# VectorE's and ScalarE's edge passes of a two-layer graph network written out without a loop

## The diff under test

The two loops over the iterations 1 to FULL - 1 (ScalarE) and 1 to FULL - 2 (VectorE) become loops of the Python program that builds the kernel. The iteration number is then a constant: every chunk's instructions stand in the program by themselves, and the counts of all waits, and the offsets into `penalty`, `node_p` and `node_j`, are constants. The order and number of the operations on data are the same. TensorE's, GpSimd's and SyncE's loops stay.

```diff
@@ -796,7 +796,7 @@
                     setup()
                 attr_out(0, 0)
                 step(0)
-                with act.Fori(1, FULL) as i:
+                for i in range(1, FULL):
                     step(i)
                 step(FULL, LEFT, last=True)
 
@@ -1068,7 +1068,7 @@
                 step(0)
                 if layer == 0:
                     dve.memset(feat_t[D:D + 1, :], 1.0).then_inc(ones_made, 1)
-                with dve.Fori(1, FULL - 1) as i:
+                for i in range(1, FULL - 1):
                     step(i)
                 step(FULL - 1, picks_end=True)
                 step(FULL, LEFT, last=True)
```

## The computation

```python
def _egnn_conv(x, src, dst, edge_attr, W_msg, W_edge, W_root, b):
    msg = x[src] @ W_msg + edge_attr @ W_edge
    agg = jax.ops.segment_max(msg, dst, num_segments=x.shape[0])
    agg = jnp.where(jnp.isneginf(agg), 0.0, agg)
    return agg + x @ W_root + b
...
h = jnp.maximum(_layernorm(x, axis=-1), 0.0)
c1 = jax.nn.leaky_relu(_egnn_conv(h, src, dst, edge_attr, W1_msg, W1_edge, W1_root, b1))
c2 = jax.nn.leaky_relu(_egnn_conv(c1, src, dst, edge_attr, W2_msg, W2_edge, W2_root, b2))
return x + c2
```

## The kernel as it stood

| | |
|---|---|
| time, median of 3 (lowest to highest) | 7501.39 us (7501.31 to 7503.46) |
| the profiled execution: time, span | 7504.05 us, 7502.1 us |
| ScalarE busy | 5991.1 us (80%), 59198 instructions |
| VectorE busy | 5442.4 us (73%), 49252 instructions |
| GpSimd busy | 5411.6 us (72%), 5725 instructions |
| TensorE busy | 4326.6 us (58%), 13948 matmuls |
| chain that ended last | VectorE 58%, "issue" 21%, VectorE's queue 14% |
| instruction queue (q14) | 1304 packets, 10.68 MB |

### Its profile

One profiled execution on the slowest core, in us unless ns is written; L12 is line 12 of the kernel. 1 busy time (PEld: TensorE's weight loads), 2 busy tenths in 40 slices (PEclk: granted clock), 3 DMA queues, 4 the chain that ended last, 5 costly groups with the idle time before them and its releaser, 6 DMA issues.

```text
span 7502.1 us, 173950 instructions
## 1 busy us (share of the span) xinstructions
PE 4326.6 (58%) x13948; PEld 2802.3 (37%) x13948; DVE 5442.4 (73%) x49252; ACT 5991.1 (80%) x59198; POOL 5411.6 (72%) x5725
## 2 busy tenths in 40 slices
PE   5666666666666666666755555555555555555554
PEld 4443444444444444444633233333232333333333
DVE  6888888888888888888266666666666666666663
ACT  5888888888888888887388887788888878888880
POOL 5777777777777777777677776777777667776776
PEclk8666666666667666667566666666666666666665
DMA  3333333333333333333233333333333333333333
GB/s 109 102 96 101 103 102 95 102 102 100 96 102 102 98 97 102 100 95 106 78 95 95 93 97 93 97 94 96 95 91 91 100 90 100 91 100 91 91 100 112
DMA packets 434203, 731.39 MB, mean 97 GB/s; under 512 B 264944, under 2 KB 277828, under 8 KB 400884
## 3 DMA queue, kind: packets, MB, share of 16 engines
q1 hardware_dynamic: 241528, 423.22, 17.3%
q0 software_dynamic: 181600, 279.30, 15.2%
q10 hardware_dynamic: 9756, 17.95, 0.8%
HBM read 397.99 MB, written 322.05 MB: 96 GB/s over the span
## 4 chain that ended last, share of the span: by engine, by line
DVE 58%; issue 21%; DVEq 14%; PE 3%; POOL 3%; DMA 1%; POOLq 0%; ACT 0%; SPq 0%; ACTq 0%
DVE pick_t L284 35%; DVE run L1055 18%; DVEq L276 13%; DVE hot L1008 4%; POOL node_in L473 2%; PE bank L600 1%; POOL rows L441 1%; PE bank L603 1%; DVE hot L1004 1%; DMA node_in<-run_rows,end_ids 1%; PE bank L518 1%; DVEq L88 0%; DVE hist L1047 0%; DVE feat_t L1070 0%; DVEq L1071 0%
## 5 line engine op out<-in xcount | busy, mean ns | idle before, releaser
L441 POOL DMA_INDIRECT rows<-msg_table,ids x5471 | 5183.4, 947 | 1946.5 <-issue 1630.3
L284 ACT COPY pick_t<-feat_t 96x1 f32 x58056 | 5636.1, 187 | 659.3 <-issue 634.9
L284 DVE COPY pick_t<-feat_t 96x1 f32 x41656 | 2998.1, 141 | 1190.1 <-issue 1165.9
L600 PE MATMUL bank<-w_blocks,attr_t 128*128 128x384 f32 (+1 forms) x3500 | 1953.7, 651 | 2986.4 <-DVE run L1055 2948.3
L600 PEld LDWEIGHTS bank<-w_blocks,attr_t 128*128 128x128 f32 (+1 forms) x3500 | 804.4, 261 | 3823.7 <-DVE run L1055 3488.5
L1055 DVE SCALAR_TENSOR_TENSOR run<-run,pen,bank 128x96 f32<-128x96 f32 x6250 | 1901.6, 304 | 365.4 <-PE bank L603 239.5
L603 PE MATMUL bank<-rows,ident 128*128 128x384 f32 (+1 forms) x3008 | 1508.4, 592 | 0.0
L603 PEld LDWEIGHTS bank<-rows,ident 128*128 128x128 f32 x3008 | 761.3, 253 | 623.7 <-issue 406.6
L1004 DVE TENSOR_TENSOR hot<-iota_bank,node_p 128x1125 bf16<-128x1125 f32 x375 | 462.4, 1233 | 0.0
L610 PE MATMUL bank<-w_msg,pick_t 96*128 96x96 f32 x1558 | 423.8, 408 | 0.0
L766 ACT COPY attr_t<-turn_a 128x512 f32<-128x512 f32 x250 | 145.0, 580 | 339.1 <-PE turn_a L575 338.4
(11 more groups left out here) (98 smaller groups left out, 1043.3 us busy)
## 6 DMA issues: line engine op xcount, KB each, us to landing
run_rows<-run SPq DMA_DIRECT2D x248, 1200.0 KB
attr<-in_edge_attr SPq DMA_DIRECT2D x250, 400.0 KB
rows<-msg_table,ids POOLq DMA_INDIRECT x5471, 2.4
msg_table<-msg_out ACTq DMA_DIRECT2D x40, 234.4 KB
out<-msg_out ACTq DMA_DIRECT2D x20, 234.4 KB
rows<-in_x SPq DMA_DIRECT2D x20, 210.0 KB
msg_out<-in_x SPq DMA_DIRECT2D x20, 210.0 KB
ids<-in_src SPq DMA_DIRECT2D x250, 12.5 KB
```

Of the source, the lines that this page charges most:

```text
L284: ins = copy(pick_t[:, c, at + n:at + n + 1], feat_bytes[:, bass.ds(address - feat_at, 4)].bitcast(F32))
L441: pool.indirect_dma_start(out=rows[:, c, t * D:(t + 1) * D], out_offset=None, in_=table, in_offset=bass.IndirectOffsetOnAxis(ap=ids[:, c, ...
L600: pe.matmul(to, attr_t[0:n * DE, c, g * P:(g + 1) * P], w_blocks[layer][0:n * DE, 0:n * D], start=True, stop=False)
```

## Expected

The prediction took VectorE to bound layer 1's edge pass and layer 0 to become bound by GpSimd. From 7501.4 us it took 140 (134 restart, 6 constant counts) and 36 (layer 0), giving 7325 us, within 7250 to 7400.

## Measured

The kernel now needs 3.4% less time.

The changed kernel takes 7246.43 us (7243.93 to 7248.29, 4 runs) against 7501.39 us before; the ratio is 0.9659, 95% interval [0.9643, 0.9676]. It is faster by 255 us, 3.4%.

A forecast was written before the change was run, and what follows sets the result against it.

The forecast's parts named there:

- The bottleneck: Edge passes: VectorE sets the pace of layer 1, 87.67 us per iteration; in layer 0 GpSimd stands close behind.
- The restart at the branch: VectorE's loop, layer 1: restart of its instruction stream after the backward branch, 3.35 us removed 40 times, 134 us.
- The constant counts: VectorE's waits: constant counts may save a few tenths of a microsecond more per iteration, 6 us added as an estimate.
- GpSimd's limit: GpSimd's waits for TensorE cap the gain: 40.0 us in layer 0, gaining about 36; 253.5 in layer 1, VectorE's gain fits.
- The strongest rival: Long straight code arrives late, 2.9 us stall once per chunk: about 7965 us; slower had a chance of 0.07 overall.
- the lower bound: GpSimd's waits all gone in both layers, near 7210 us, which the prediction did not expect.

## Afterwards

### Why the prediction was right in direction and too small in size

The cause of the outcome: VectorE's stream of small instructions got shorter. In layer 1, where VectorE sets the pace, its iteration of three chunks fell from 87.77 to 81.43 us. Three quarters of that come from the constant counts, which need no register operations: with straight code and the register operations of the loop kept, the kernel took 7411.2 us (86.15 us per iteration), and without them 7246.4 us. The missing branch gives the other quarter. Of the whole 255 us, 165 came with the constants and the rest with the branch. In layer 0 the end of the pass moved by 31.4 us only, because GpSimd's gathers, 1.25 us each, then stand back to back. In layer 1 the branch gave 60 us and the constants 184 us, and 18 us were lost at its end, where GpSimd was no longer ahead: 226 us, where the forecast had 140.

Point by point:

- **The bottleneck was read rightly.** The prediction had VectorE as the pace of layer 1 and GpSimd close behind. With about half of the gathers left out, the kernel before took 7497.1 us (one execution), so GpSimd had not been setting its pace. The gain comes through VectorE: with its pass alone written out the kernel took 7245.4 us.
- **The restart at the branch, forecast at 3.35 us per iteration, 134 us, was mis-sized.** Alone it is worth 1.6 us, some 60 us in layer 1. The third chunk did lose 3.4 us, but the first chunk of the next iteration grew by 1.6 us and the second by 0.3 us: in the loop the long load of the copies' addresses (1.23 us) lay inside the idle stretch at the branch, and without the branch the long ones (1.78 and 1.11 us) lie behind the first column, where the copies wait for them. The prediction compared one interval, from chunk start to chunk start, and did not ask what the stretch had covered. It also counted 40 times; VectorE's loop has 39 iterations.
- **The constant counts, forecast at "a few tenths" per iteration, 6 us in all, are the step that failed.** They are worth 4.7 us per iteration, 184 us in layer 1 (from the fourth chunk to the fifth from the end, 3359.5 us with register operations and 3175.9 us without). The prediction gives no row for its few tenths. A misreading on record fits it: VectorE's pass was taken to begin, in straight code, with the chunk at 3847.6 us, whose 0.98 us per column are the loop's pace, so that constants seemed to change next to nothing. It is the first chunk of the loop; the straight chunks ahead of it, from 3765.3 us on, run at 0.91 us. The chunks behind the loop could have told it as well: in the trace of the kernel before the copies between 7306 and 7323 us mostly have no idle time ahead of them. That the first straight chunk behind the loop took as long (35.1 us) as one in the loop (35.4 us) was two effects of opposite sign, the constants (faster) and the address wait come back (slower): with the register operations but no branch it is 36.9 us, with neither 35.0 us.
- **GpSimd's limit, with 40.0 and 253.5 us of waits as what could be had, was right in kind and mis-sized by the resting distance.** Each of those waits holds the 0.30 us that stand between any two gathers. Here are two gathers of the kernel before (GpSimd's timeline, layer 0):

```profile
2837.41 0.94 POOL L441 DMA_INDIRECT rows<-msg_table,ids  x1 [0.30 <-issue]
2839.89 0.94 POOL L441 DMA_INDIRECT rows<-msg_table,ids  x1 [1.54 <-PE bank L610]
```

  The second waited 1.24 us, not 1.54. Without 0.30 us for each of 41 and 102 waits, 27.7 and 222.9 us could be had, 250.6 us, which puts the floor at 7251 us. The kernel stands at 7246 us, on that floor; the gathers' own busy time fell besides, from 5183.4 to 5175.1 us. So the lower bound of "near 7210 us" was too low, the time that the range called its lower end was the floor itself, and in layer 0 the same rows give 28 us, not 36 (measured: 31.4).
- **The strongest rival, straight code that arrives late (7965 us), did not happen.** The stretch of 2.9 us at each iteration is gone and none took its place; the instruction queue moved 7.97 MB instead of 10.68 MB. The Trainium skill, "Runtime: NRT & Kernel Launch", section "Instruction fetch mechanics", says that an engine fetches the next block of straight code while it executes the current one, and that a taken branch out of the blocks at hand stops it for a fetch. The traces agree in that the idle stretch of 4.63 us at the loop's start is seen with the branch and is absent without it, though the kernel gained 1.6 us per iteration and not 4.6 from its absence. That the stretch is such a fetch, no run here shows.

What stays open: how a register operation lengthens the stream. VectorE's trace has some 103 of them per iteration in the loop of layer 1, and they cost 4.7 us; with 76 of them they cost 3.5 us. Both are 0.046 us each, close to the operation's own 0.04 us, but the cost is uneven, 0.07 to 0.08 us in most columns with copies and none in those without. Whether that is a later start of the next address load (0.59 us), which stands between the register operation and the next copies, was not tried. Nor was ScalarE's straight code by itself.

### What to carry to other kernels

Where an engine is fed with many operations of a few tenths of a microsecond, count the register operations between them, not the busy time alone: a wait whose count is worked out from the loop's variable cost 0.046 us per column on average here, and 75 columns of it (3.5 us; 4.7 us with the register operations at chunk and bank starts) outweigh the one backward branch (1.6 us). Before a stall is booked as gain, ask which other wait lies inside it; and before idle time of the next engine is booked as room, take off the distance that it keeps even when nothing holds it up. When a bound of the next engine can be worked out, it belongs into the range, not beside it.

### What the runs showed of the hardware that was not expected

One register operation of 0.04 us ahead of a column lengthens VectorE's median column from 0.911 to 0.983 us, though the column's own work, 0.30 us and eight copies of 0.57 us in all, is as long as before; a column without copies gets no longer. At the loop's backward branch VectorE stands idle for 4.63 us, of which only 1.6 us are gained without it. And GpSimd's gathers do not slow VectorE's copies in a way that shows: with 12 gathers per chunk instead of 21 or 22, VectorE's iteration in layer 1 is 87.70 us against 87.77 us in the kernel before and 81.37 against 81.43 us in the changed one.
